# Twelve of the first pass's value tiles on VectorE at the end of the token network, and several steps of the attention order two banks later

## The chip, the cores and the metric

The kernel runs on the 8 cores of one Trainium2 chip, each with two of the sixteen images. A core has TensorE (matrix products), VectorE, ScalarE and GpSimd, and queues that start transfers. The time is the device time of the slowest core, in microseconds (us).

## The reference

What is computed, cut to what matters here:

```python
x = x + windowed_attention(group_norm(x))        # 7x7 windows, 4 heads
x = two_token_mlps(x)                            # layer norms and gelu MLPs, "L1"
t = x as tokens                                  # [16, 3136, 32]
for layer in (L2, L3):
    u = layer_norm(t)
    q, k, v = u @ Wq, u @ Wk, u @ Wv
    t = t + softmax(causal(q @ k.T / sqrt(32))) @ v
    u = layer_norm(t)
    t = t + expert_choice_ffn(u)                 # 16 experts, each takes its 8 best tokens
```

## The kernel before

The kernel has three stages: the window attention, the token network (class `TokenMlps`, which the diff calls the network), and `attention_and_experts`. The last two meet at the change. Tokens of an image are held as 25 tiles of 128 (the last of 64), 32 channels each.

The token network works through ten steps `g` (five chunks of tiles, two layers). VectorE's `post(g)` takes the reciprocal roots of a step (a row of small instructions, `roots`) and calls `finish(g)`, two instructions (L1532, L1537) that write the result. TensorE's `back(g)` may use its bank again after `finish(g - 2)` has released it (`ob_read`). The roots of step 7 also give the layer norm's factors `front.RSTD` of image 0's tiles 0 to 23 (L1561), those of the last two steps (`last_two`) the factor of tile 24.

From these come the *values*, three instructions for a range of tiles, each an elementwise instruction with two inputs in SBUF: `scaled` (L238, RES times RSTD into V), `high` (L244, the same rounded, twice) and `low` (L249, the rest). Before, GpSimd makes all of them for image 0 in the pieces `V_PARTS` = tiles 0 to 3, 4 to 11, 12 to 23, and 24, the first three once `ob_read` tells that `finish(7)` has begun its second instruction, the last after `finish(8)`'s first. TensorE then runs a few filler matmuls and six items (L1640 turns a block of four value tiles, needing the first piece for block 0 and the second for blocks 1 and 2; L1649 makes a block of queries); ScalarE copies each (L1717, L1721) and VectorE completes the queries (L1591). The block of instructions ends when all engines are through, and the attention block begins.

The attention block has four *passes*: two layers by two images. A pass has 84 banks of scores, and 85 banks of maxima that have to be there before the scores of their block of 512 queries. One list, `WORK`, gives the order for every engine: each step has a time counted in score banks, and the list is sorted by that time halved (so in pairs of banks) and then by kind (`RANK`). Each engine walks through the list, does its own part of each step and waits for what the step needs. TensorE writes into a ring of seven banks, and a bank has to be read before it is written again. The kinds that matter: `score` (TensorE L846, exponential on ScalarE L1004, for diagonal banks a mask on GpSimd L710), `max` (TensorE L863, VectorE L1171), `pv` (TensorE L941, a batch of up to 12 score banks times V), `final`, `vT` (L893, values turned, copied by ScalarE L1024), `q` (L901, then ScalarE L1032 and VectorE L1206), and for the next pass's layer norm `res` (mean, centred rows and sum of squares: GpSimd for image 1 in the first layer, VectorE later), `rs` (two ScalarE instructions, L992 and L995) and `vr` (the three value instructions, GpSimd). The experts of a pass (`ffn` steps, `FFN` gives their times) run under the next pass: among them `merge`, then `kept` (TensorE L781, waiting for VectorE's L1068; then eight or nine VectorE instructions), `gate_exp` and so on.

`values_at(p)` is the time, from the start of the pass before, at which the values of pass `p` are begun (1 for pass 1, 50 for passes 2 and 3), and `VALUES_TO_MAX` the least distance from there to the pass's first maximum.

Of the kernel before, what the change touches and what calls it, by code (L numbers as in the profile page):

```python
# [347 lines left out]
def attention_and_experts(nc, m, k, weights, experts, front, out):  # L348
# [74 lines left out]
    def ffn_base(p):  # L423
        return (p + 1) * PER

    FFN = {"xt0": 8, "xt1": 15, "lg": 17, "top": 19, "merge": 22, "kept": 25, "gate_exp": 28, "pick": 30, "total": 31,
           "wt": 32, "pool": 34, "mean": 37, "hidden": 39, "second": 41, "back": 44, "out0": 47, "out1": 48}
# [7 lines left out]
    VALUES_TO_MAX = 14  # L435
# [39 lines left out]
    for p in range(PASSES):  # L475
# [5 lines left out]
        for f in range(NJ):  # L481
            if p == 0:
                at = min(max_time(max_at(0, f)) - 8, 2 * f - 20)
            elif p == 1:
                at = (p - 1) * PER + (4, 12, 20, 28, 38, 48, 58)[f]
                at = min((x[0] for x in BATCHES), key=lambda t: abs(t - at))
            else:
                at = (p - 1) * PER + values_at(p) + (9, 11, 14, 16, 19, 21, 22)[f]
            if p or f >= front.MOVED:
                timed += [(at, ("vT", p, f)), (at + (4 if p < NB else 3), ("q", p, f))]  # L490
        if p:
            at = (p - 1) * PER + values_at(p)
            if p < NB:
                for part, x in enumerate((0, 6)):
                    timed += [(at - 29, ("res", p, part)), (at - 11, ("rs", p, part)), (at - 9 + x, ("vr", p, part))]
            else:
                for part, res in enumerate((0, 5, 10)):
                    timed += [(at + res, ("res", p, part)), (at + res + 3, ("rs", p, part)), (at + res + 3, ("vr", p, part))]
# [743 lines left out]
class TokenMlps:  # L1242
# [235 lines left out]
    def run(self, front, weights):  # L1478
# [19 lines left out]
        with ExitStack() as ctx:  # L1498
# [19 lines left out]
            ob_full, ob_read, next_in = sem("ob_full"), sem("ob_read"), sem("next_in")  # L1518
# [5 lines left out]
            with nc.Block() as block:  # L1524
                @block.vector
                def _(dve):
                    def finish(g, first):
# [13 lines left out]
                    def post(g):  # L1541
# [18 lines left out]
                        if g in ROOTS:  # L1560
                            nc.vector.tensor_copy(front.RSTD[:, 0, t0:t1], RT[:, w:w + t1 - t0])  # L1561
                        finish(g, 0)
                        if 0 < g <= NQ:
                            self.times(dve, 2 + g, a2, b2, w)

# [158 lines left out]
                def _(pool):  # L1724
                    made = [0]

                    def values(a, b):
                        for part in (front.scaled, front.high, front.low):

                            made[0] += 1  # L1730
                            part(nc.gpsimd, 0, a, b).then_inc(front.value_step, 1)
                            pool.wait_ge(front.value_step, made[0])
# [5 lines left out]
                    pool.wait_ge(ob_read, NG - 2)  # L1738
                    for part in V_PARTS[:-1]:
                        values(*part)  # L1740
# [968 lines left out]
```

## Time and profile before

| | |
|---|---|
| median of 3 runs | 627.25 us (627.08 to 628.23) |
| the profiled execution, its own time | 628.32 us |
| its span, slowest core (core 4) | 626.6 us |
| spans of the eight cores | 620.2 to 626.6 us |
| TensorE, VectorE, ScalarE, GpSimd busy on core 4 | 89%, 75%, 60%, 28% |
| mean granted clock of TensorE, all cores | 0.949 to 0.959 |

The span runs from a core's first to its last instruction; the time of an execution also has what lies around it. TensorE has two clock levels, 2.4 GHz (1.00 in the tables) and 1.2 GHz (0.50). Names such as `attn_r` are tiles of the program, L893 is a line of the kernel.

### The profile page before, as it was taken

To read this page: it belongs to the slowest core of one execution; us is meant where nothing else is said; L and a number is where in the kernel's file an instruction comes from. 1 tells how busy PE (TensorE), PEld (TensorE's weight loads), DVE (VectorE), ACT (ScalarE), POOL (GpSimd) and SP (SyncE) were. 2 spreads that over 40 slices of the span, in tenths; PEclk is the share of its full clock that TensorE was granted. 3 is DMA by queue.
4 is the path that set the end of the run, shared out by engine and by line. 5 is a ranking of instruction groups with operands and counts; after the bars stand their busy time and mean duration, and the time that the engine had idled before them with its cause. 6 is when DMAs were issued, how large, how long until landed. Compare 5 with 4: busy or idle time off the path is not lost.

```text
span 626.6 us, 15534 instructions; the slowest of 8 cores (620.2 to 626.6 us)
## 1 busy us (share of the span) xinstructions
PE 560.6 (89%) x6044; PEld 422.0 (67%) x6044; DVE 467.8 (75%) x1134; ACT 374.2 (60%) x772; POOL 173.8 (28%) x329
## 2 busy tenths in 40 slices
PE   5899998988999579998998997899997899999966
PEld 4776766767756357776785876786675787677824
DVE  8758999787768878875788774788777678876341
ACT  6549888685566335667656464656565656576621
POOL 7723333300111785111241104252002452100110
PEclk9999999899999886999999797899899899999996
DMA  7200000000000000000000000000000000000101
GB/s 142 94 2 3 2 3 2 3 2 3 1 1 2 0 2 1 2 1 3 2 1 2 2 1 2 3 1 1 2 2 1 2 3 1 1 3 2 28 1 26
DMA packets 29120, 5.61 MB, mean 9 GB/s; under 512 B 28152, under 2 KB 28312, under 8 KB 29048
## 3 DMA queue, kind: packets, MB, share of 16 engines
q1 hardware_dynamic: 29048, 4.62, 4.8%
q8 instruction: 48, 0.79, 0.5%
q14 instruction: 24, 0.20, 0.1%
HBM read 2.26 MB, written 0.80 MB: 5 GB/s over the span
## 4 chain that ended last, share of the span: by engine, by line
PE 40%; DVE 17%; POOL 3%; issue 2%; ACT 1%; SPq 0%; DMA 0%; ACTq 0%; DVEq 0%; POOLq 0%
PE attn_r L941 13%; DVE attn_mx L1171 10%; PE attn_r L846 10%; PE attn_r L863 8%; PE attn_r L912 2%; PE attn_r L830 2%; DVE attn_qT L1206 1%; PE attn_r L893 1%; PE attn_r L773 1%; PE attn_r L854 1%; PE attn_sm L817 1%; PE attn_sm L811 1%; POOL attn_half L654 1%; ACT attn_hi L1032 0%; POOL attn_vr L249 0%
## 5 line engine op out<-in xcount | busy, mean ns | idle before, releaser
L1171 DVE TENSOR_REDUCE attn_mx<-attn_r 128x1 f32<-128x512 f32 (+4 forms) x336 | 190.4, 624 | 27.9 <-PE attn_r L863 26.1
L1004 ACT ACTIVATE attn_e<-attn_r 128x512 f32<-128x512 f32 (+2 forms) x336 | 169.3, 576 | 60.8 <-PE attn_r L846 59.8
L846 PE MATMUL attn_r<-attn_qT,attn_vT 128*128 128x512 f32 (+4 forms) x436 | 123.6, 383 | 8.7 <-DVE attn_mx L1171 3.7
L863 PE MATMUL attn_r<-attn_vT,attn_qT 128*128 128x512 f32 (+3 forms) x436 | 122.3, 382 | 6.4 <-DVE attn_qT L1206 4.7
L863 PEld LDWEIGHTS attn_r<-attn_vT,attn_qT 128*128 128x128 f32 x436 | 75.7, 201 | 28.7 <-DVE attn_mx L1171 9.9
L941 PE MATMUL attn_r<-attn_e,attn_v 128*32 128x128 f32 (+1 forms) x2600 | 91.4, 284 | 0.2
L846 PEld LDWEIGHTS attn_r<-attn_qT,attn_vT 128*128 128x128 f32 x436 | 71.6, 195 | 28.4 <-DVE attn_mx L1171 9.5
L941 PEld LDWEIGHTS attn_r<-attn_e,attn_v 128*32 128x32 f32 x2600 | 79.9, 116 | 15.0 <-DVE attn_mx L1171 7.1
L710 POOL TENSOR_SCALAR_AFFINE_SELECT attn_e<-attn_e 128x128 f32<-128x128 f32 (+2 forms) x76 | 24.6, 329 | 117.7 <-ACT attn_e L1004 115.7
L717 POOL TENSOR_TENSOR T<-T,attn_ot 128x128 f32<-128x128 f32 (+1 forms) x28 | 12.0, 429 | 140.1 <-DVE attn_ot L1229 140.1
L1949 POOL TENSOR_SCALAR win_xw<-win_xr,win_mv,win_rs 32x343 f32<-32x343 f32 (+7 forms) x42 | 31.4, 763 | 63.2 <-PE win_yp L2120 54.8
L1015 ACT COPY attn_o<-attn_r 128x128 f32<-128x128 f32 (+1 forms) x28 | 7.2, 258 | 50.1 <-PE attn_r L941 50.1
L2177 ACT COPY win_mq<-win_pq 32x392 f32<-32x392 f32 x64 | 30.7, 480 | 1.6 <-PE win_pk L1990 0.7
L1997 PE MATMUL win_sl<-win_mq,win_xw 128*64 128x196 f32 x256 | 24.5, 332 | 2.9 <-DMA win_mq<-win_nmt 2.9
L1997 PE MATMUL win_mx<-win_mk,win_xw 128*64 128x196 f32 x256 | 25.1, 338 | 2.0 <-ACT win_mk L2184 1.9
L1024 ACT CAST attn_vT<-attn_r 128x512 fp32r<-128x512 f32 (+1 forms) x25 | 13.2, 531 | 22.2 <-PE attn_r L893 22.2
L1171 DVE TENSOR_REDUCE attn_mt<-attn_r 64x1 f32<-64x512 f32 (+1 forms) x28 | 16.9, 613 | 12.4 <-PE attn_r L863 12.2
L1997 PEld LDWEIGHTS win_mx<-win_mk,win_xw 128*64 128x64 f32 x256 | 19.7, 140 | 5.4 <-issue 3.9
L2190 ACT ACTIVATE win_exq<-win_exq 128x784 f32<-128x784 f32 x16 | 13.7, 857 | 16.0 <-DVE win_exq L2310 15.8
L1227 DVE RECIPROCAL attn_rd<-attn_r 128x4 f32<-128x4 f32 (+1 forms) x28 | 5.0, 177 | 24.5 <-PE attn_r L912 24.3
L2243 ACT COPY win_yb<-win_yp 64x512 f32<-64x512 f32 x32 | 18.5, 578 | 7.3 <-PE win_yp L2120 6.8
L2299 DVE COPY win_mk<-win_pk 32x392 f32<-32x392 f32 x32 | 18.2, 567 | 6.3 <-PE win_pk L1990 5.8
(418 smaller groups left out, 954.4 us busy)
## 6 DMA issues: line engine op xcount, KB each, us to landing
attn_qT<-attn_nm SPq DMA_DIRECT2D x96, 0.5 KB, 2.0
win_mq<-win_zero SPq DMA_DIRECT2D x1, 784.0 KB, 8.9
T<-in_x SPq DMA_DIRECT2D x2, 384.0 KB, 4.2
win_mk<-win_zero SPq DMA_DIRECT2D x1, 588.0 KB, 5.4
L2f_wide<-in_L_wide SPq DMA_DIRECT2D x1, 544.5 KB, 4.9
L3f_wide<-in_L_wide SPq DMA_DIRECT2D x1, 544.5 KB, 4.6
win_mq<-win_nmt SPq DMA_DIRECT2D x32, 3.1 KB, 1.7
out<-T SPq DMA_DIRECT2D x2, 256.0 KB, 3.2
```

The costliest lines, as they stand in the source:

```text
L710: nc.gpsimd.affine_select(out=e, in_=e, compare_op=ALU.is_ge, fill=0.0, base=0, pattern=pattern, channel_multiplier=-1).then_inc(mask_done, 1)
L846: last = nc.tensor.matmul(bank_of(x)[:, o:o + c1 - c0], VT[:, p % 2, u * P:(u + 1) * P], QT_[:, p % 2, j * QB + c0:j * QB + c1], start=Tru ...
L863: return nc.tensor.matmul(bank_of(x)[:, o:o + c1 - c0], QT_[:, p % 2, q0:q0 + P], VT[:, p % 2, c0:c1], start=start, stop=stop)
L941: last = nc.tensor.matmul(bank[C * i:C * i + C, 0:b - a], V[0:r, p % 2, u, :], E[0:r, n % RE, o + a:o + b], start=u == same[0], stop=u == ...
L1004: nc.scalar.activation(E[0:r, n % RE, 0:w], bank_of(x)[0:r, 0:w], ACT.Exp).then_inc(exp_done, 1)
L1171: return nc.vector.tensor_reduce(to, frm, AX.X, ALU.max)
L1949: last = engine.tensor_scalar(dst, s, MV[:, img, 0:1], RS[:, img:img + 1], ALU.subtract, ALU.mult)
L1997: last = nc.tensor.matmul(bank[half * SLOT:(half + 1) * SLOT, c0:c0 + HK], window(n, 2 * p + half), buf[:, slot, half, p].rearrange("p h c ...
L2177: last = nc.scalar.copy(MQ[XROW:KR, q_slot(n), :, :, h, :], PQ[h * C:(h + 1) * C, 0:NW * K].rearrange("p (w f c) -> p f w c", f=2, c=K))
L2190: nc.scalar.activation(EXQ[:], EXQ[:], ACT.Exp).then_inc(exq_done, 1)
L2243: last = nc.scalar.copy(YB[r, n % 2, :, :, half, :].rearrange("p a h c -> p (a h) c"), YP[r, :].rearrange("p (a c) -> p a c", c=C))
L2299: last = nc.vector.tensor_copy(MK[XROW:KR, k_slot(n), :, :, h, :], PK[h * C:(h + 1) * C, 0:NW * K].rearrange("p (w f c) -> p f w c", f=2, ...
```

## The change

The first two of the four pieces are no longer GpSimd's: VectorE makes pieces 0 to 3 and 4 to 11 in `post(7)`, right after it has copied the factors and ahead of `finish(7)`, waiting for itself after each instruction; GpSimd makes pieces 12 to 23 and 24, the former as soon as the factors are there (`front_root`). In the order of the attention block, `rs` and `vr` of image 1's second part (pass 1) go from -10 and -2 to -1 and 3; `kept` goes from 25 to 27; `vT` and `q` of passes 2 and 3 go one or two banks later, and by two goes the earliest time of their first maximum. `gate_exp` and `mean` move by one.

```diff
--- before.py
+++ after.py
@@ -423,8 +423,8 @@
     def ffn_base(p):
         return (p + 1) * PER
 
-    FFN = {"xt0": 8, "xt1": 15, "lg": 17, "top": 19, "merge": 22, "kept": 25, "gate_exp": 28, "pick": 30, "total": 31,
-           "wt": 32, "pool": 34, "mean": 37, "hidden": 39, "second": 41, "back": 44, "out0": 47, "out1": 48}
+    FFN = {"xt0": 8, "xt1": 15, "lg": 17, "top": 19, "merge": 22, "kept": 27, "gate_exp": 29, "pick": 30, "total": 31,
+           "wt": 32, "pool": 34, "mean": 36, "hidden": 39, "second": 41, "back": 44, "out0": 47, "out1": 48}
 
     def values_at(p):
 
@@ -432,7 +432,7 @@
             return 1
         return ffn_base(p - NB) + FFN["out1"] + 2 - (p - 1) * PER
 
-    VALUES_TO_MAX = 14
+    VALUES_TO_MAX = 16
 
 
     MAX_TIMES = []
@@ -485,14 +485,14 @@
                 at = (p - 1) * PER + (4, 12, 20, 28, 38, 48, 58)[f]
                 at = min((x[0] for x in BATCHES), key=lambda t: abs(t - at))
             else:
-                at = (p - 1) * PER + values_at(p) + (9, 11, 14, 16, 19, 21, 22)[f]
+                at = (p - 1) * PER + values_at(p) + (11, 13, 15, 18, 20, 22, 24)[f]
             if p or f >= front.MOVED:
                 timed += [(at, ("vT", p, f)), (at + (4 if p < NB else 3), ("q", p, f))]
         if p:
             at = (p - 1) * PER + values_at(p)
             if p < NB:
-                for part, x in enumerate((0, 6)):
-                    timed += [(at - 29, ("res", p, part)), (at - 11, ("rs", p, part)), (at - 9 + x, ("vr", p, part))]
+                for part, (rs, vr) in enumerate(((-10, -8), (-1, 3))):
+                    timed += [(at - 29, ("res", p, part)), (rs, ("rs", p, part)), (vr, ("vr", p, part))]
             else:
                 for part, res in enumerate((0, 5, 10)):
                     timed += [(at + res, ("res", p, part)), (at + res + 3, ("rs", p, part)), (at + res + 3, ("vr", p, part))]
@@ -1515,7 +1515,8 @@
             U = pb("u", [P, 512])
             OB = [pb(f"ob{i}", [P, 512]) for i in range(2)]
 
-            ob_full, ob_read, next_in = sem("ob_full"), sem("ob_read"), sem("next_in")
+            ob_full, ob_read, next_in, front_root, rest_step = (sem("ob_full"), sem("ob_read"), sem("next_in"),
+                                                                sem("front_root"), sem("rest_step"))
             first_full, v_turned, q_high, q_made = sem("first_full"), sem("v_turned"), sem("q_high"), sem("q_made")
 
             def item_bank(i):
@@ -1524,6 +1525,8 @@
             with nc.Block() as block:
                 @block.vector
                 def _(dve):
+                    made = [0]
+
                     def finish(g, first):
 
                         q, i = STEPS[g]
@@ -1558,10 +1561,20 @@
                             for n, (a3, b3) in enumerate((CHUNKS[2], (CHUNKS[3][0], GROUPS)), 1):
                                 self.times(dve, n, a3, b3, w + (a3 - a2) * LANES)
                         if g in ROOTS:
-                            nc.vector.tensor_copy(front.RSTD[:, 0, t0:t1], RT[:, w:w + t1 - t0])
+                            nc.vector.tensor_copy(front.RSTD[:, 0, t0:t1], RT[:, w:w + t1 - t0]).then_inc(front_root, 1)
+                            dve.wait_ge(front_root, 1)
+                            for part in V_PARTS[:2]:
+                                values(*part)
                         finish(g, 0)
                         if 0 < g <= NQ:
                             self.times(dve, 2 + g, a2, b2, w)
+
+                    def values(a, b):
+                        for part in (front.scaled, front.high, front.low):
+
+                            made[0] += 1
+                            part(nc.vector, 0, a, b).then_inc(front.value_step, 1)
+                            dve.wait_ge(front.value_step, made[0])
 
                     def last_two():
 
@@ -1728,16 +1741,15 @@
                         for part in (front.scaled, front.high, front.low):
 
                             made[0] += 1
-                            part(nc.gpsimd, 0, a, b).then_inc(front.value_step, 1)
-                            pool.wait_ge(front.value_step, made[0])
+                            part(nc.gpsimd, 0, a, b).then_inc(rest_step, 1)
+                            pool.wait_ge(rest_step, made[0])
 
                     for g in range(1, NG):
                         if g > 2:
                             pool.wait_ge(ob_full, g - 1)
                         self.square_z(pool, g)
-                    pool.wait_ge(ob_read, NG - 2)
-                    for part in V_PARTS[:-1]:
-                        values(*part)
+                    pool.wait_ge(front_root, 1)
+                    values(*V_PARTS[2])
                     pool.wait_ge(ob_read, NG - 1)
                     values(*V_PARTS[-1])
 
```

## Rows read from the trace of the kernel before

**Rows 1.** Cores: span from first to last instruction, mean granted TensorE clock.

```profile
core 2: 620.6 us, clock 0.953
core 4: 626.6 us, clock 0.952
```

**Rows 2.** The page: shares of the chain of work that ended last.

```profile
PE 40%; DVE 17%; POOL 3%; issue 2%; ACT 1%; SPq 0%; DMA 0%; ACTq 0%; DVEq 0%; POOLq 0%
```

**Rows 3.** TensorE's waits in attention: for whom, us in total, times, longest.

```profile
PE attn_r L893 <- POOL attn_vr L249: 4.7, 2, 2.3
PE attn_sm L781 <- DVE attn_ffn_keep L1068: 4.0, 4, 1.2
```

**Rows 4.** Timeline at the network's end: start, us, engine, line, count, idle before.

```profile
207.61 0.18 DVE L1561 COPY attn_rstd<-mlp_rt 128x24 f32<-128x24 f32 x1
208.28 0.56 DVE L1537 TENSOR_TENSOR T<-mlp_x,mlp_weights 128x384 f32<-128x384 f32 x1
208.30 0.71 PE L1627 MATMUL mlp_ob<-mlp_backb,mlp_z 128*128 128x128 f32 x4 [1.61 <-DVE mlp_x L1532]
209.22 1.14 PE L1600 MATMUL mlp_h<-ident 128*128 128x128 f32 x8
211.56 0.88 DVE L1322 SCALAR_TENSOR_TENSOR mlp_rt<-mlp_tm,mlp_rt 128x17 f32<-128x17 f32 x1
213.83 0.66 PE L1640 MATMUL mlp_h<-ident_r,attn_vr 128*128 128x128 f32 x4 [2.54 <-POOL attn_vr L249]
213.85 0.85 POOL L238 TENSOR_TENSOR attn_v<-attn_res,attn_rstd 128x372 f32<-128x372 f32 x1
214.57 0.42 DVE L1537 TENSOR_TENSOR T<-mlp_x,mlp_weights 128x256 f32<-128x256 f32 x1
214.78 1.52 POOL L244 TENSOR_TENSOR attn_vr<-attn_res,attn_rstd 128x744 fp32r<-128x744 f32 x1
215.49 1.08 DVE L1537 TENSOR_TENSOR T<-mlp_x,mlp_weights 128x256 f32<-128x256 f32 x1
216.37 1.88 POOL L249 TENSOR_TENSOR attn_vr<-attn_v,attn_vr 128x768 fp32r<-128x768 f32 x1
216.61 2.20 DVE L1591 SCALAR_TENSOR_TENSOR attn_qT<-attn_hi,lo_q,mlp_h 128x512 fp32r<-128x512 f32 x3
219.01 0.32 POOL L249 TENSOR_TENSOR attn_vr<-attn_v,attn_vr 128x64 fp32r<-128x64 f32 x1
```

**Rows 5.** Stretch, length, busy (x) of the five engines, granted clock, DMA share, GB/s.

```profile
216.00:220.00 4.00, 1.21 (x4) 0.47 (x3) 2.82 (x5) 1.69 (x4) 3.18 (x6) 0.50 0.00 0
```

**Rows 6.** Timeline of the opening of attention.

```profile
230.38 0.40 PE L901 MATMUL attn_r<-attn_vT,L2a_A 128*128 128x512 f32 x1
232.73 0.31 ACT L992 ACTIVATE attn_lnv<-attn_var,attn_eps 128x13 f32<-128x13 f32 x1 [3.71 <-POOL attn_var L667]
233.79 0.75 DVE L1206 SCALAR_TENSOR_TENSOR attn_qT<-attn_hi,lo_q,attn_r 128x512 fp32r<-128x512 f32 x1 [2.60 <-ACT attn_hi L1032]
```

**Rows 7.** Timelines around the kept step: core 4 (two rows), then core 2.

```profile
344.22 0.68 PE L781 MATMUL attn_sm<-attn_ffn_keep,to_lanes 16*128 16x65 f32 x2 [1.19 <-DVE attn_ffn_keep L1068]
346.73 4.83 PE L941 MATMUL attn_r<-attn_e,attn_v 128*32 128x128 f32 x84
...
342.32 2.83 PE L941 MATMUL attn_r<-attn_e,attn_v 128*32 128x128 f32 x84
```

**Rows 8.** Timeline where the values of pass 2 are due.

```profile
382.61 3.02 ACT L1004 ACTIVATE attn_e<-attn_r 128x512 f32<-128x512 f32 x6
383.24 0.50 PE L846 MATMUL attn_r<-attn_qT,attn_vT 128*128 128x512 f32 x1 [1.40 <-ACT attn_e L1004]
386.08 1.09 PE L893 MATMUL attn_r<-ident_r,attn_vr 128*128 128x128 f32 x4 [2.35 <-POOL attn_vr L249]
388.32 0.60 POOL L238 TENSOR_TENSOR attn_v<-attn_res,attn_rstd 128x248 f32<-128x248 f32 x1 [2.13 <-ACT attn_rstd L995]
388.38 4.06 PE L941 MATMUL attn_r<-attn_e,attn_v 128*32 128x128 f32 x80
```

## The prediction

> **What bounds the kernel now.** I read the spans of the cores first [rows 1]: the time is that of core 4 (626.6 us), while core 2 needs 620.6. The chain that ended last [rows 2] is mostly TensorE, then VectorE, in the attention block, and GpSimd has 3%. So an edit counts where TensorE is kept waiting. The waits of TensorE [rows 3] name two that the diff touches: `attn_r` L893 for GpSimd's values (4.7 us in two waits, one where pass 2 opens and one where pass 3 does), and the kept matmul L781 for VectorE (four waits of 1.2 us; the fourth is the last pass, whose order does not change). Then I read two seams in order of time: the network's end, where the twelve tiles move [rows 4, 5], and the opening of attention [rows 6]; and the two steps that move [rows 7, 8].
>
> **The network's end.** Before, GpSimd starts the values once VectorE's `finish(7)` has released it, and ends with the piece for tile 24 at 219.01 + 0.32 = 219.33; VectorE's last q ends at 216.61 + 2.20 = 218.81 [rows 4]. The two engines end together, so taking work off GpSimd gains nothing unless VectorE has room, and VectorE has none: it works through this whole stretch.
>
> Added to VectorE are six instructions of 124, 248, 256, 248, 496 and 512 elements, put ahead of `finish(7)`. VectorE's rows with two SBUF inputs give 0.56 us for 384 elements and 0.42 for 256 [rows 4], so about 1.1 ns an element and 0.14 fixed: 0.28, 0.41, 0.42, 0.41, 0.67, 0.69, in all 2.88 us. GpSimd keeps tiles 12 to 23: 0.85, 1.52 and 1.88 us [rows 4].
>
> Both engines now start at the same signal, 207.61 + 0.18 = 207.8, and every one of the nine instructions reads two SBUF tensors. Rows of before show what that does. VectorE's L1322, on 17 elements, takes 0.88 us from 211.56, though 124 elements should cost it 0.28: the rest is GpSimd, which is at work on its own L244 until 212.4. L1537 on 256 elements takes 1.08 us from 215.49 where its twin at 214.57 takes 0.42; it ends 0.27 after GpSimd's L244 (216.30) [rows 4]. So I let the engines take turns: a held VectorE instruction ends its streaming time (its cost less 0.14) after the other's end, and a held GpSimd one saves about 0.17. From 207.85: V 208.1, G 208.75, V 209.0, G 210.3, V 210.6, G 212.25, V 212.5, then two free ones to T = 214.0. The Trainium skill, SBUF — State Buffer, section Who interferes with whom, has it that a VectorE instruction with two SBUF inputs and a GpSimd instruction that reads SBUF block each other fully; by that rule, with no part of the fixed cost hidden, T would be 207.85 + 2.88 + 4.25 = 215.0, one microsecond more. The rows' ends agree with a full block, their remainders with my smaller figure.
>
> After T comes what VectorE did from 207.7 to 216.57, 8.9 us. Five of its instructions stood held there for 2.7 us together (the two in [rows 4] for 0.68 and 0.66), and GpSimd is now done by 212.3, so 6.2 remain: 220.2, and the three q's 2.2: 222.4. TensorE is later still. Its `back(9)` waits for the first half of `finish(7)`, which moves from 208.24 to 214.0 + 0.55 = 214.6. From that release to the end of the filler matmuls took 210.36 - 208.24 = 2.1 us, and from the second value item (213.83) to the last q (218.81) 5.0; the first item adds 0.6: 222.3. But TensorE will have stood idle some 7.5 us by then. Before, idle spells of 1.6 and 2.5 us led to the lower clock (0.50 is 1.2 GHz) in 216 to 220 [rows 5], and so the items are already priced at it; `back(9)` and the fillers are not, which adds about 1.5. I take the block's end at 223.7, **+4.4**. Bounds: without any holding T is 211.0 and the end 219.4 to 221.0 (0 to +1.7); with the whole durations in turn and the low clock, +5.7. I take the upper half, as the holding stands in rows of this very stretch. GpSimd's piece for tile 24 (three instructions, the last 0.32) runs at 219 under VectorE's work: nothing.
>
> **The opening of attention.** ScalarE stands 3.71 us before L992, waiting for GpSimd's variance of the second part of image 1; behind it in its queue stands the high part of q block 4, for which VectorE then waits 2.60 us [rows 6]. The diff moves that root from -10 to -1, by when the variance (232.7) is long there. L901 ends at 230.8, so ScalarE could copy at once, and VectorE's L1206 would start at 231.45 and not at 233.79: -2.35. TensorE's clock would also fall less (its wait was 2.85); VectorE fills the stretch, so this is worth at most 0.7. **-2.7**, bounds -2.0 and -3.6. The moved value part (4.3 us on GpSimd) now goes behind the masks of scores 0 to 2, and is first needed by a vT tile 25 banks later: nothing.
>
> **Kept.** One pair of banks later, TensorE no longer waits 1.19 at L781. It runs on to the pv batch, whose bank is freed by VectorE's next maximum, some 0.6 after the keep step: 0.9 earlier. But VectorE's own kept work (2 us) lay under that batch, and now comes after it, ahead of the next maxima: I find these 0.45 later, and the next batch within 0.2 of before. On a core with full clock this is 0 (-0.9 to +0.45 a pass). On core 4 the wait was followed by the low clock: its batch of 84 matmuls took 4.83 us where core 2's took 2.83 [rows 7], and core 4 came to pass 2's values 41.9 us after L781 (344.22 to 386.08) [rows 7, 8], core 2 38.7 after. If that fall goes, the slowest core gains 3.1. I take half: **-1.5**. Moving gate_exp and mean by one stays inside their pair of banks: nothing.
>
> **Later passes' values, two banks later.** Where pass 2 opens, TensorE waits 1.40 for ScalarE, issues a score at 383.24, then stands 2.35 until GpSimd's values are in, at 386.08; the pv batch behind it runs 388.38 to 392.44 at low clock [rows 8]. In the new order scores 144 and 145 and one maximum come first, then that pv batch, and only then vT. Their banks come free at ScalarE's pace (six exponentials in 3.02 us from 382.61), so the batch can start at 384.6, 3.7 earlier, and end between 387.3 (core 2's batch at full clock took 2.83 us for 84, so 2.7 for 80) and 388.7. What is late next is the second value part: its root no longer stands behind the vT copy in ScalarE's queue, so its first instruction starts at 386.3 and not 388.32, and it lands at 389.4. So vT 1 can start at 389.4 and not at 392.37: -3.0. The first maximum of the pass still waits about 1 us for its q. I take -2.8 for each of two openings, **-5.6**; bounds -1 (the wait only moves) and -5.1 (392.44 to 387.3) each. The maxima's earliest time, two later, moves one maximum by one pair: nothing.
>
> **Sum.** 4.4 - 2.7 - 1.5 - 5.6 = -5.4. The profiled execution took 628.3 (its span 626.6), so 622.9; the median shown is 1.1 lower, 627.25, so **621.9**.
>
> **Rivals.**
> (a) The engines don't hold each other, as L1537 at 214.57 began under GpSimd's L238 (213.85 to 214.70) and took only 0.42 [rows 4]: seam +0.3, time 617.8. Against it are five held rows. Chance 0.15.
> (b) The clock stays up at the pass openings and kept, so pv batches of 4.06 us shrink to 2.7, and the wait behind them is short: some 4 more off, 618. For it: the waits before the fall go; against: the 1.40 stays, and the value part then lands late. 0.10.
> (c) Slower: the wait at vT only moves to the second value part. If this lands at 392.4 or later, each opening gives nothing, and the sum is 4.4 - 2.7 = +1.7, with kept's 0.45 in three passes +3: 629 to 630. Decisive is whether that part's first GpSimd instruction starts before about 389.3; the queue says 386.3. 0.15.
> (d) Seam and gains cancel: seam +5.7, openings -1.5 each: 627. 0.08.
> Forecast: 0.52, its own range 618.5 to 625.
>
> The range from (a) and (b) nearly to (c) is 616.5 to 627.5. Within 0.2% (1.25 us, about what a measurement can tell) 0.08; faster 0.77, slower 0.15.
>
> **What the profile after would show.** VectorE's six value instructions stretched, to above 5 us from first to last, and `finish(7)` about 6 us later; the attention block starting some 4 us later; no 3.71 us wait at L992; no wait at L781 and none for the first vT of passes 2 and 3, but perhaps one of up to 1.2 at the second. I am wrong if the six end by 211, if the seam costs over 6, or if new waits of TensorE over 2 us stand at vT, q or the maxima.

## The result: 0.3% slower, not 0.9% faster

The changed kernel took 629.0 us (median), the kernel before 627.4 us in the runs beside it: ratio 1.0032, 95% interval 1.0018 to 1.0046, so 2.0 us slower. The forecast was 621.9 us, in a range of 616.5 to 627.5. The profiled execution's slowest core is core 1 (span 628.5 us); the spans go from 620.8 to 628.5 us. Below, "before" is core 4 as in [rows 2 to 8], and "after" is core 1. Behind the seam the lines of the network's end have moved: L1561 is now L1564, L1532 L1535, L1537 L1540, L1600 L1613, L1627 L1640, L1640 L1653. The lines of attention kept their numbers.

The chain that ended last, in shares [rows 2]:

```profile
PE 38%; DVE 20%; issue 2%; ACT 2%; DMA 1%; POOL 0%; SPq 0%; DVEq 0%; ACTq 0%
```

GpSimd has left the chain, and VectorE has what it lost. TensorE's waits in attention [rows 3] (whom it waited for: us, times, longest):

```profile
PE attn_r L863 <- DVE attn_qT L1206: 3.7, 7, 1.1
PE attn_r L846 <- ACT attn_e L1004: 3.3, 3, 1.6
PE attn_r L846 <- DVE attn_mx L1171: 2.9, 5, 1.3
PE attn_r L863 <- DVE attn_mx L1171: 2.7, 7, 0.7
...
PE attn_r L941 <- DVE attn_mx L1171: 1.8, 3, 0.6
...
PE attn_sm L781 <- DVE attn_ffn_keep L1068: 0.4, 1, 0.4
```

The 4.7 us at L893 for GpSimd's values are gone. The 4.0 us at L781 were three waits of 1.19 us and one of 0.39 behind the last pass; the three are gone, and the one is what is left. Waits for a query (`attn_qT`) or a maximum (`attn_mx`) are not new, as these rows of before show:

```profile
PE attn_r L863 <- DVE attn_qT L1206: 4.7, 5, 2.8
PE attn_r L846 <- DVE attn_mx L1171: 3.7, 6, 1.3
```

The longest of them, 2.8 us, stood in the opening of attention and is gone. From 244 us on, behind that opening, L863 waited 1.7 us for queries before and waits 3.4 us now. Over all of attention, its waits for maxima grew from 0.8 to 2.7 us, and 1.8 us at L941 are new.

**The network's end** [rows 4], first VectorE's rows, then GpSimd's, then TensorE's, with the idle time before an instruction in brackets:

```profile
206.64 0.18 DVE L1564 COPY attn_rstd<-mlp_rt 128x24 f32<-128x24 f32 x1
206.85 0.29 DVE L238 TENSOR_TENSOR attn_v<-attn_res,attn_rstd 128x124 f32<-128x124 f32 x1
207.18 0.91 DVE L244 TENSOR_TENSOR attn_vr<-attn_res,attn_rstd 128x248 fp32r<-128x248 f32 x1
208.12 1.53 DVE L249 TENSOR_TENSOR attn_vr<-attn_v,attn_vr 128x256 fp32r<-128x256 f32 x1
209.69 1.90 DVE L238 TENSOR_TENSOR attn_v<-attn_res,attn_rstd 128x248 f32<-128x248 f32 x1
...
212.33 0.69 DVE L249 TENSOR_TENSOR attn_vr<-attn_v,attn_vr 128x512 fp32r<-128x512 f32 x1
...
207.89 1.48 POOL L244 TENSOR_TENSOR attn_vr<-attn_res,attn_rstd 128x744 fp32r<-128x744 f32 x1
209.45 1.86 POOL L249 TENSOR_TENSOR attn_vr<-attn_v,attn_vr 128x768 fp32r<-128x768 f32 x1
...
213.67 1.22 PE L1640 MATMUL mlp_ob<-mlp_backb,mlp_z 128*128 128x128 f32 x4 [7.94 <-DVE mlp_x L1535]
```

Read the second and third columns: VectorE's instruction of 248 elements takes 1.90 us where 0.42 would do, and ends 0.3 us behind GpSimd's at 209.45 + 1.86 = 211.31. From 206.85 to 213.02 the six take 6.17 us.

**The opening and the kept step** [rows 6, 7]. ScalarE's second root has no wait any more (it had 3.71), and TensorE reaches the batch of 84 before the kept matmul:

```profile
236.53 0.31 ACT L992 ACTIVATE attn_lnv<-attn_var,attn_eps 128x13 f32<-128x13 f32 x1
...
345.21 2.83 PE L941 MATMUL attn_r<-attn_e,attn_v 128*32 128x128 f32 x84 [0.59 <-DVE attn_mx L1171]
351.71 0.73 PE L863 MATMUL attn_r<-attn_vT,attn_qT 128*128 128x512 f32 x2 [0.70 <-DVE attn_mx L1171]
```

**Where the values of pass 2 are due** [rows 8], and where those of pass 3 are:

```profile
381.18 1.11 PE L846 MATMUL attn_r<-attn_qT,attn_vT 128*128 128x512 f32 x4 [1.57 <-ACT attn_e L1004]
382.86 3.72 PE L941 MATMUL attn_r<-attn_e,attn_v 128*32 128x128 f32 x80
386.50 0.66 PE L893 MATMUL attn_r<-ident_r,attn_vr 128*128 128x128 f32 x4
387.52 0.56 PE L893 MATMUL attn_r<-ident_r,attn_vr 128*128 128x128 f32 x4
391.98 1.56 PE L863 MATMUL attn_r<-attn_vT,attn_qT 128*128 128x128 f32 x7 [0.75 <-DVE attn_qT L1206]
395.52 1.51 PE L863 MATMUL attn_r<-attn_vT,attn_qT 128*128 128x128 f32 x4 [0.70 <-DVE attn_qT L1206]
...
480.05 2.39 PE L941 MATMUL attn_r<-attn_e,attn_v 128*32 128x128 f32 x80
...
488.57 1.97 PE L863 MATMUL attn_r<-attn_vT,attn_qT 128*128 128x128 f32 x7 [1.10 <-DVE attn_qT L1206]
```

GpSimd's second value part of pass 2 in the changed kernel, its first and its last instruction:

```profile
384.11 0.61 POOL L238 TENSOR_TENSOR attn_v<-attn_res,attn_rstd 128x248 f32<-128x248 f32 x1
...
385.89 1.28 POOL L249 TENSOR_TENSOR attn_vr<-attn_v,attn_vr 128x512 fp32r<-128x512 f32 x1
```

And two rows of before, vT 1 of pass 2 and the batch of 80 in pass 3:

```profile
392.37 0.66 PE L893 MATMUL attn_r<-ident_r,attn_vr 128*128 128x128 f32 x4
...
487.48 4.00 PE L941 MATMUL attn_r<-attn_e,attn_v 128*32 128x128 f32 x80
```

Count from the score matmul at the top of each list: vT 1 came 9.1 us after it before (392.37 - 383.24) and comes 6.3 us after it now (387.52 - 381.18). That is the 2.8 us forecast for one opening, and it is really there. Some 4 us further down it is being spent: TensorE waits twice for a query, in both openings (the row at 488.57 is pass 3's first such wait), where before it waited once, 1.02 us in pass 2 and 0.54 in pass 3. In pass 3 the clock then falls: from 488 to 494 us the granted clock was 0.50.

To see how much stays, I use the time between two fixed instructions of VectorE: from the L1229 of query block 3 of the pass before to that of block 4; the opening lies between them. The medians over the eight cores:

| | round the opening of pass 2 | of pass 3 |
|---|---|---|
| before | 27.2 us | 24.5 us |
| after | 25.5 us | 25.9 us |

So pass 2 gains 1.7 us and pass 3 loses 1.4: both together give 0.3 us where the forecast had 5.6. On three cores, pass 3's takes 23.2 us, but the slowest core is not one of them.

### The profile page after: what moved, and what is told of

The parts are those of the page before. It is cut to its first block, busy times and chain, and to the rows that moved or that the text cites. A ratio compares the mean times of both kernels' runs of the same rounds, so it can differ in the third digit from the quotient of the medians.

```text
span 628.5 us, 15531 instructions; the slowest of 8 cores (620.8 to 628.5 us)
## 1 busy us (share of the span) xinstructions
PE 564.0 (90%) x6044; PEld 424.7 (68%) x6044; DVE 471.8 (75%) x1140; ACT 375.4 (60%) x772; POOL 169.7 (27%) x323
## 4 chain that ended last, share of the span: by engine, by line
PE 38%; DVE 20%; issue 2%; ACT 2%; DMA 1%; POOL 0%; SPq 0%; DVEq 0%; ACTq 0%
PE attn_r L941 13%; DVE attn_mx L1171 13%; PE attn_r L846 8%; PE attn_r L863 8%; DVE attn_qT L1206 2%; PE attn_r L912 2%; PE attn_r L830 1%; PE attn_r L893 1%; ACT attn_e L1004 1%; DMA attn_qT<-attn_nm 1%; PE attn_sm L817 1%; PE attn_r L854 1%; PE attn_r L773 1%; PE attn_r L750 1%; PE attn_sm L811 1%
## 5 line engine op out<-in xcount | busy, mean ns | idle before, releaser
L863 PE MATMUL attn_r<-attn_vT,attn_qT 128*128 128x512 f32 (+3 forms) x436 | 123.3, 385 | 7.4 <-DVE attn_qT L1206 3.7
L863 PEld LDWEIGHTS attn_r<-attn_vT,attn_qT 128*128 128x128 f32 x436 | 76.2, 204 | 30.1 <-DVE attn_mx L1171 12.3
L941 PE MATMUL attn_r<-attn_e,attn_v 128*32 128x128 f32 (+1 forms) x2600 | 88.5, 278 | 2.0 <-DVE attn_mx L1171 1.8
L941 PEld LDWEIGHTS attn_r<-attn_e,attn_v 128*32 128x32 f32 x2600 | 77.8, 113 | 16.2 <-DVE attn_mx L1171 8.4
L2009 PE MATMUL win_sl<-win_mq,win_xw 128*64 128x196 f32 x256 | 24.5, 333 | 2.6 <-DMA win_mq<-win_nmt 2.6
```

What stands on the lines that cost most here:

```text
L863: return nc.tensor.matmul(bank_of(x)[:, o:o + c1 - c0], QT_[:, p % 2, q0:q0 + P], VT[:, p % 2, c0:c1], start=start, stop=stop)
L941: last = nc.tensor.matmul(bank[C * i:C * i + C, 0:b - a], V[0:r, p % 2, u, :], E[0:r, n % RE, o + a:o + b], start=u == same[0], stop=u == ...
L2009: last = nc.tensor.matmul(bank[half * SLOT:(half + 1) * SLOT, c0:c0 + HK], window(n, 2 * p + half), buf[:, slot, half, p].rearrange("p h c ...
```

## The experiments

Sixteen kernels, each timed in five rounds against the kernel before. A ratio of 1.001 is 0.63 us. The diffs are against the kernel before, unless another is named.

### The parts of the change one by one

**seam_only**: the changed kernel's network's end with the order of before (the first two pieces on VectorE; `FFN`, `VALUES_TO_MAX`, the offsets of vT, q, `rs` and `vr` untouched).

> Only the network's end as after: VectorE makes twelve tiles, the attention order is that of before. Theory 1 (the two engines hold each other, and finish(7) comes 6 us later): the attention block starts 4.8 us later and nothing gives it back, so 4 to 5.5 us slower than before, near 632. Rival (the cost is swallowed by slack in the attention opening, where GpSimd's variance is awaited anyway): under 2 us slower.

**order_only**: the reverse, all changes of the order, with the values made by GpSimd as before.

> All three changes of the attention order, the values made by GpSimd alone as before. Theory 1 (new waits for q take most of what the moved values give): 2.5 to 4 us faster than before, near 624.5. Rival, the prediction's own sum without the seam: 9.8 us faster, near 617.6.

**image1_only**:

```diff
-                for part, x in enumerate((0, 6)):
-                    timed += [(at - 29, ("res", p, part)), (at - 11, ("rs", p, part)), (at - 9 + x, ("vr", p, part))]
+                for part, (rs, vr) in enumerate(((-10, -8), (-1, 3))):
+                    timed += [(at - 29, ("res", p, part)), (rs, ("rs", p, part)), (vr, ("vr", p, part))]
```

> Only the second part of image 1's factors and values moved (-10 to -1, -2 to 3). Theory 1: VectorE's wait of 2.6 us for the high part of q goes, and TensorE-bound stretches carry it to the end: 2 to 3 us faster, near 625. Rival (it is given back later, as other work catches up): under 0.8 us faster.

**kept_only**: `"kept": 25, "gate_exp": 28` to 27 and 29, `"mean": 37` to 36.

> Only the kept step (and gate_exp, mean) moved. Theory 1 (VectorE's kept work comes out from under the pv batch, the wait is worth no more than that, and what it saves is now and then a fall of the clock): within 1 us of before. The prediction's step: 1.5 us faster.

**later_only**: `VALUES_TO_MAX` 14 to 16, and

```diff
-                at = (p - 1) * PER + values_at(p) + (9, 11, 14, 16, 19, 21, 22)[f]
+                at = (p - 1) * PER + values_at(p) + (11, 13, 15, 18, 20, 22, 24)[f]
```

with q three banks behind its vT, as in both kernels, so q moves too.

> Only vT and q of passes 2 and 3 and the earliest maximum moved, all else as before. Theory 1 (q now stands right ahead of its maxima, TensorE waits for q's copies in place of the values): 0 to 2.5 us faster. The prediction's step: 5.6 us faster. Rival 2 (the openings lose by the lower clock): no faster or slower than before.

| kernel | median us | ratio (95%) | worth | forecast |
|---|---|---|---|---|
| seam_only | 631.1 | 1.0057 (1.0042 to 1.0072) | +3.6 us | +4.4 |
| image1_only | 625.1 | 0.9958 (0.9943 to 0.9974) | -2.6 | -2.7 |
| kept_only | 626.1 | 0.9989 (0.9976 to 1.0001) | -0.7 | -1.5 |
| later_only | 627.6 | 1.0005 (0.9991 to 1.0019) | +0.3 | -5.6 |
| order_only | 625.6 | 0.9962 (0.9946 to 0.9979) | -2.4 | -9.8 |

Three of four steps are within 0.8 us of the forecast. The fourth is 5.9 us off, of an error of 7.1 us. The four add up to 0.6 us, the changed kernel measured 2.0: the difference is within the intervals of five ratios.

### Which piece of the later values fails

**vt_only**: the earliest maximum and vT two later, q left at its old times.

```diff
-    VALUES_TO_MAX = 14
+    VALUES_TO_MAX = 16
...
-                at = (p - 1) * PER + values_at(p) + (9, 11, 14, 16, 19, 21, 22)[f]
+                at = (p - 1) * PER + values_at(p) + (11, 13, 15, 17, 20, 22, 23)[f]
...
-                timed += [(at, ("vT", p, f)), (at + (4 if p < NB else 3), ("q", p, f))]
+                timed += [(at, ("vT", p, f)), (at + (4 if p < NB else (1, 1, 2, 2, 2, 2, 2)[f]), ("q", p, f))]
```

> Order of before, but in passes 2 and 3 only vT goes two banks later; q stays at its old time, so one or two banks behind vT instead of three. Theory 1 (the waits for q ahead of the maxima took the gain): the openings of passes 2 and 3 get shorter by 1 to 2 us each than with q moved too, 2 to 4 us faster than before. Rival (the stretch is bound by ScalarE's and VectorE's copies behind vT, wherever q stands): the same as before within 1 us, and TensorE's wait moves from the maxima to q.

**q_only**: `VALUES_TO_MAX` 16, vT at its old times, the queries two banks later (offsets 5, 5, 4, 5, 4, 4, 5 behind vT).

> The kernel before, with only the queries of passes 2 and 3 moved to the changed kernel's times (two later) and the earliest maximum two later; vT stays where it was. Theory 1, q's delay costs by itself: the wait at the first vT for GpSimd's values stays (2.3 us each) and the waits of TensorE for attn_qT of about 3 us an opening come on top: ratio 1.003 to 1.010 (629 to 633 us). Theory 2, q's delay costs nothing alone, as the maxima have slack while vT stands early, and only both together collide: 0.999 to 1.002.

**gate_only**: `VALUES_TO_MAX` 16 and nothing else. In the list this takes the first maximum of the pass from one pair of banks to the next (from 148 to 150), and with it the mask that its bank begins with (from 146 to 148), and moves nothing more.

> The kernel before, with only the earliest time of the first maximum of passes 2 and 3 two later (16 for 14). Theory 1: nothing that can be measured, 0.998 to 1.002, since it moves one maximum by one pair. Theory 2, the gain of the run with vT moved alone (0.985) came from this and not from vT: 0.985 to 0.992, with the wait at vT shorter though vT did not move.

**after_q_old**: the changed kernel itself, with q back at its old times (offsets as in vt_only).

> The changed kernel whole (its network's end, its openings, its kept, its values and its earliest maxima), with one thing put back: the queries of passes 2 and 3 at the times that they had before, so one or two banks behind their vT and not three (two vT steps come one bank earlier, so that each stays in a pair of banks of its own ahead of its q). Theory 1, the step that failed is that q went later with vT: the openings of passes 2 and 3 now give what they gave with vT moved alone (about 10 us), so the ratio to the kernel before is 1.0032 less 0.015, about 0.988 (618 to 621 us), and TensorE's waits for attn_qT in those openings are under 0.5 us in all. Theory 2, vT's gain needs the seam of before (all engines come to pass 2 otherwise aligned): 0.996 or more (625 us or more), with q waits gone but others in their place.

| | q as before | q two later |
|---|---|---|
| vT as before, maximum later | gate_only 0.9926 (0.9899 to 0.9953) | q_only 1.0077 (1.006 to 1.0095) |
| vT two later, maximum later | vt_only 0.9853 (0.9828 to 0.9879) | later_only 1.0005 (0.9991 to 1.0019) |

after_q_old: 620.1 us, 0.9892 (0.9873 to 0.991).

The table is a sum in itself. From the first row to the second, vT later gives 0.73% in one column and 0.72% in the other, so 4.5 us. From left to right, q later costs 1.51% and 1.52%, so 9.5 us. And gate_only against before is 0.74%, 4.6 us, for one maximum. That last one is neither nothing, as the prediction and theory 1 had it, nor the whole gain of vt_only, as theory 2 had it: it is half. It is half of why vt_only gave 9.2 us where 2 to 4 were expected. A single one of these differences is uncertain by 0.2 to 0.4%, and if the rows agree the columns must agree too, so the 0.01% is one coincidence and more than the intervals promise. The lower row is not quite one kernel twice either: vt_only has vT 3 and vT 6 one bank earlier than later_only. The changed kernel with its queries put back is 8.8 us faster than the changed kernel (1.0032 less 0.9892), which is the proof on the kernel in question. Its opening of pass 2:

```profile
381.06 1.11 PE L846 MATMUL attn_r<-attn_qT,attn_vT 128*128 128x512 f32 x4 [1.55 <-ACT attn_e L1004]
...
396.17 2.83 PE L941 MATMUL attn_r<-attn_e,attn_v 128*32 128x128 f32 x84
```

The batch of 84 starts 15.1 us after the score matmul, where in the changed kernel it starts at 399.91 - 381.18 = 18.7. The table's measure is 21.8 us round the opening of pass 2 and 20.5 round that of pass 3, where the changed kernel has 25.5 and 25.9.

### Why a later query costs so much

Maxima of query block f need q f. In the order of before, q 0 and q 1 stand in pairs 146 and 148, and the first maxima of their blocks in 148 and 152: one pair and two pairs between. gate_only makes it two and two. The changed kernel moves q 0 and q 1 to 148 and 150 and the first maximum to 150, but not the maxima from 152 on: one and one. All later blocks have three pairs or more in every kernel. So the loss should come from the first two queries and from their distance to the maxima (theory A), or from the copies of the other five among busier queues (theory B).

**q01_late** and **q26_late**: gate_only with only the first two queries later (offsets 5, 5, 3, 3, 3, 3, 3 behind vT), and with only the other five (3, 3, 4, 5, 4, 4, 5).

> The kernel before with the earliest maximum two later, and only the queries of blocks 0 and 1 of passes 2 and 3 two banks later. Theory A: all of the loss that all seven gave, ratio 1.005 to 1.010 where the same kernel with no query moved gave 0.9926. Theory B: little of it, 0.993 to 0.997.

> The kernel before with the earliest maximum two later, and only the queries of blocks 2 to 6 of passes 2 and 3 later, at the changed kernel's times. Theory A: as with none moved, 0.991 to 0.995. Theory B: nearly all of the loss, 1.003 to 1.008.

**after_max_later**: the changed kernel with `VALUES_TO_MAX` 19, so the queries stay late and the maxima make room: two pairs and two pairs.

> The changed kernel with only the earliest maximum of passes 2 and 3 three banks later (19 for 16), so the first maxima of blocks 0 and 1 stand two pairs of banks behind their queries and not one. Theory A, the loss is that distance: it comes back, 618 to 622 us, ratio 0.986 to 0.992, like the run with the queries at their old times (0.9892). Theory B, the loss is the later queries' copies among the maxima: nothing comes back, 1.001 to 1.005, or it gets slower as the maxima run late against their scores.

q01_late: 630.7 us, 1.0061 (1.0043 to 1.008). q26_late: 624.0 us, 0.9943 (0.9922 to 0.9964). after_max_later: 623.8 us, 0.9946 (0.9929 to 0.9963).

Against gate_only's 0.9926, the first two queries cost 1.35% (8.5 us), the other five 0.17% (1.1 us, not told from nothing by the intervals). Theory B, the other five by themselves, is out. Which of q 0 and q 1 costs more is open, as no run moved one alone. Restoring the distance by moving the maxima gives 0.86% (5.4 us) back of the 1.40% that moving the queries back gives: less than theory A expected (0.986 to 0.992), so part of it has another price, which the next kernel shows. The mechanism itself can be read in VectorE's timeline of the opening of pass 2. First gate_only, core 0:

```profile
388.94 0.75 DVE L1206 SCALAR_TENSOR_TENSOR attn_qT<-attn_hi,lo_q,attn_r 128x512 fp32r<-128x512 f32 x1 [0.41 <-ACT attn_hi L1032]
389.61 1.27 DVE L1171 TENSOR_REDUCE attn_mt<-attn_r 64x1 f32<-64x512 f32 x2
...
390.99 0.73 DVE L1206 SCALAR_TENSOR_TENSOR attn_qT<-attn_hi,lo_q,attn_r 128x512 fp32r<-128x512 f32 x1
391.65 1.67 DVE L1171 TENSOR_REDUCE attn_mx<-attn_r 128x4 f32<-128x512 f32 x4
```

Then q01_late, core 0:

```profile
388.52 1.27 DVE L1171 TENSOR_REDUCE attn_mt<-attn_r 64x1 f32<-64x512 f32 x2
...
390.67 0.75 DVE L1206 SCALAR_TENSOR_TENSOR attn_qT<-attn_hi,lo_q,attn_r 128x512 fp32r<-128x512 f32 x1 [0.69 <-ACT attn_hi L1032]
392.24 1.68 DVE L1171 TENSOR_REDUCE attn_mx<-attn_r 128x4 f32<-128x512 f32 x4 [0.82 <-PE attn_r L863]
...
395.95 1.68 DVE L1171 TENSOR_REDUCE attn_mx<-attn_r 128x1 f32<-128x128 f32 x4 [0.52 <-PE attn_r L863]
```

And what TensorE and ScalarE do in q01_late, core 0:

```profile
388.17 0.40 PE L901 MATMUL attn_r<-attn_vT,L3a_A 128*128 128x512 f32 x1
...
390.05 0.59 ACT L1032 CAST attn_hi<-attn_r 128x512 fp32r<-128x512 f32 x1
...
391.47 1.41 PE L863 MATMUL attn_r<-attn_vT,attn_qT 128*128 128x128 f32 x7 [0.76 <-DVE attn_qT L1206]
```

With a query early, VectorE copies it while it still has maxima of other blocks to take: query, maxima, query, maxima, with one gap of 0.41 us. With the query late, the chain is in series. The query's product is there at 388.6, its copy on ScalarE starts at 390.05 behind roots and exponentials that stand ahead of it in the queue, VectorE completes it at 390.67 to 391.42, TensorE makes the bank of the maximum at 391.47, VectorE starts on that at 392.24. VectorE idles 0.69, 0.82 and 0.52 us, 2.0 in all, and the end of the opening comes 1.9 us later on the median core (26.9 us for 25.0 by the measure above, and in pass 3 26.2 for 24.5).

These two openings hold only a part of the 8.5 us. Two more measures by L1229, which runs once for each block of a pass, show where the rest is: both openings with what follows them (from block 3 to block 6 of passes 1 and 2, added up), and the stretches of the kept steps that run under pass 2 (block 0 to 2) and under pass 3 (block 0 to 3). Medians over the eight cores of one execution of each kernel, in us (in vt_only the kept stretch under pass 2, and in later_only the one under pass 3, take 1.5 us less than the median on half of the cores and 1.5 more on the others):

| kernel | both openings | kept under pass 2 | kept under pass 3 |
|---|---|---|---|
| before | 94.9 | 22.2 | 42.3 |
| gate_only | 92.6 | 20.7 | 42.3 |
| q26_late | 92.8 | 20.7 | 42.3 |
| q01_late | 96.3 | 22.2 | 43.9 |
| q_only | 99.6 | 20.7 | 42.3 |
| vt_only | 86.3 | 22.2 | 42.3 |
| later_only | 95.0 | 20.7 | 43.8 |
| after | 95.5 | 21.2 | 42.8 |
| after_q_old | 86.2 | 21.2 | 42.8 |
| after_max_later | 90.5 | 21.2 | 44.3 |

On the changed kernel the openings hold the whole effect: 9.3 us between after and after_q_old, where 8.8 were measured. From gate_only to q01_late they hold 3.7 us; 3.1 more arise in the two kept stretches, where the diff moves nothing (last section), and the rest is open. Of gate_only's own gain of 4.6 us the openings hold 2.3, all of it in that of pass 2, and the kept stretch under pass 2 another 1.5. The openings do not add up as the ratios did, either: later queries cost 7.0 us in them with vT as before and 8.7 with vT later, and once the first two queries are late the other five cost 3.3 more (q_only beside q01_late), which q26_late alone does not show. So the direction of each step is shown, while the neat sum of the ratios is in part luck.

### How much distance is enough, and the best version

**best**: the kernel before (its network's end, its kept) with the two edits that gain: image1_only's and vt_only's. **best_max_later**: the same with `VALUES_TO_MAX` 18.

> The kernel before with its own network's end and kept, and two changes: image 1's second root and values later as in the changed kernel, and vT of passes 2 and 3 two later with q at its old times. Theory 1, the two act at different places and add up: 0.9958 times 0.9853 = 0.981, about 615.3 us. Theory 2, the first only shifts where the clock falls and the second takes the same gain: 0.984 to 0.986, no better than vT alone (617 us).

> The best version so far (image 1's second part later, vT two later, queries old; 0.9815) with the earliest maximum another two banks later (18), which moves block 0's first maxima one pair further from their query. By both theories little is left to gain, as that version's trace has no wait for a query's copy at block 0: 0.980 to 0.983. A gain of more than 0.2% would say that the maxima's waits for the queries' copies were not all gone.

best: 615.6 us, 0.9815 (0.9796 to 0.9834), 11.6 us faster than before; the product of its two parts, 0.9958 and 0.9853, is 0.9811. Its two openings take 20.5 us each on most cores. best_max_later: 618.8 us, 0.9873 (0.985 to 0.9897), 3.6 us worse than best, where no change was expected (0.980 to 0.983). So the maxima's own lateness costs too, 0.58%; the edit moves all three maxima of block 0 and three of block 1 to a later pair. Added to the 0.9892 of after_q_old it makes 0.995, close to what after_max_later measured (0.9946), though that one moves the maxima by three banks and not two. At the opening of pass 2, TensorE's waits in best_max_later, core 0:

```profile
PE attn_r L901 <- ACT attn_vT L1024: 1.0, 2, 0.8
PE attn_r L941 <- DVE attn_mx L1171: 0.5, 1, 0.5
```

In best, the first is 0.2 us and the second is absent. Of the three distances tried for block 0, two pairs did best: with one pair TensorE and VectorE stand for the query; with three, the copies of vT and the maxima are what TensorE stands for, 1.3 us more at this opening.

### The seam: what the two engines cost each other

**in_turn** and **finish_first**, both against seam_only: in the first, GpSimd waits until VectorE's six instructions are done; in the second, `finish(7)` stands ahead of VectorE's values.

```diff
-                    pool.wait_ge(front_root, 1)
+                    pool.wait_ge(front.value_step, 6)
                     values(*V_PARTS[2])
```

> Seam as in seam_only, but GpSimd begins its tiles 12 to 23 only when VectorE is through with its six instructions. Theory 1 (mutual holding): the six take 2.9 us together instead of 6.2, finish(7) comes 3.2 us earlier than in seam_only, and GpSimd's three now hold VectorE's roots, as they did before; the attention block starts 1 to 3 us later than before, time 628.5 to 630. Rival (the lengths of the six are the engine's own on this data, no holding): still 6.2 us, and later still by the lost overlap.

```diff
-                            for part in V_PARTS[:2]:
-                                values(*part)
                         finish(g, 0)
+                        if g in ROOTS:
+                            for part in V_PARTS[:2]:
+                                values(*part)
```

> Seam as in seam_only (attention order of before), but VectorE does finish(7) first and then its twelve tiles. Theory 1 (half of the seam's cost is TensorE's 7.9 us of idle time behind finish(7) and the low clock after it): the attention block starts 2 to 3 us later than before instead of 4.8, time 629 to 630. Rival (the two engines' mutual holding is the whole cost): 4 to 4.8 us later as in seam_only.

in_turn: 627.8 us, 1.0022 (1.0003 to 1.004). finish_first: 629.4 us, 1.0044 (1.0027 to 1.0061). VectorE in in_turn, core 7:

```profile
206.04 0.42 DVE L244 TENSOR_TENSOR attn_vr<-attn_res,attn_rstd 128x248 fp32r<-128x248 f32 x1
206.49 0.43 DVE L249 TENSOR_TENSOR attn_vr<-attn_v,attn_vr 128x256 fp32r<-128x256 f32 x1
206.95 0.42 DVE L238 TENSOR_TENSOR attn_v<-attn_res,attn_rstd 128x248 f32<-128x248 f32 x1
...
210.37 1.08 DVE L230 SCALAR_TENSOR_TENSOR attn_res<-attn_mean,T 128x32 f32<-128x32 f32 x1
```

The same instructions that took 0.91, 1.53 and 1.90 us take 0.42, 0.43 and 0.42; the six are through in 3.1 us, not 6.2, and the attention block begins 1.7 us later than before, not 4.8, counted from the copy of the factors (finish_first: 2.4). The last row shows that the holding has moved and not gone: an instruction on 32 elements takes 1.08 us once GpSimd is at work. To start the engines one behind the other, which gives GpSimd the later start, is 0.35% (2.2 us) better than to start them together; in_turn and finish_first are not told apart. None of the three beats the network's end of before.

## Why the prediction was wrong

- **What bounds the kernel**: right. The two waits for GpSimd's values and those of the kept step went when their causes went [rows 3]. One reading was off: of the four waits at L781 three had 1.2 us, and the fourth, of the last pass, 0.39.
- **The seam, +4.4**: right in mechanism and nearly in size. End of the six instructions: 6.15 us after the copy's end by the forecast, 6.2 us measured. TensorE's idle time: 7.5 us forecast, 7.94 measured. Start of the block, counted from the copy: +4.4 forecast, +4.8 measured; in time of the kernel +3.6 us (seam_only). It rested on rows of before that showed held instructions, though no row showed VectorE making values. The Trainium skill, SBUF — State Buffer, section Who interferes with whom, says that a VectorE instruction with two inputs in SBUF contends with a GpSimd instruction that reads SBUF, and calls such contention "an exclusive lock"; seam_only beside in_turn agrees, as only GpSimd's start differs between 6.2 and 3.1 us for the six. Rival (a), no holding, is out.
- **The opening, -2.7**: right, -2.6 us in image1_only. In the changed kernel the milestone moves by 2.6 us (the block starts 4.8 later, the first L1229 comes 2.2 later, counted from the copy); in image1_only it comes 1.7 us earlier, and the interval of its ratio (1 us to either side) takes in the rest.
- **Kept, -1.5**: sign right, -0.7 us, and that is not told from nothing (interval to 1.0001). Its wait left L781, as forecast, and came back as 0.59 us ahead of the batch and 0.70 at a maximum. The half of 3.1 us that I took for the slowest core's clock was too much.
- **Later passes' values, -5.6**: the step that failed; later_only measured +0.3. It has three pieces. The other two than vT were dismissed in a sentence each.
  - *vT later*: right in its mechanism, and worth -4.5 us. The batch of 80 now runs where TensorE stood. The moment of vT 1 came out by luck, though (6.2 us behind the score matmul by the forecast, 6.3 measured). The forecast has it wait for the second value part. But vT 1 turns tiles 4 to 7, and the kernel makes the values of passes 2 and 3 in the parts 0 to 7, 8 to 15 and 16 to 24, so vT 1 needs only the first. The second part landed as forecast (385.89 + 1.28 = 387.17, 6.0 us behind the score matmul), and vT 1 came behind other matmuls without a wait.
  - *"The first maximum of the pass still waits about 1 us for its q"*: the order moves q with vT but keeps the maxima from 152 on where they are. So q 1 has one pair left of its two, and q 0 one pair where the later maximum alone would have given it two. The later queries cost 9.5 us, not 0; q 0 and q 1 alone cost 8.5 (q01_late), of which 3.7 lie in the openings.
  - *"The maxima's earliest time, two later, moves one maximum by one pair: nothing"*: it does move one maximum by one pair, and alone that gave 4.6 us. This maximum had waited 1.02 us for its query in the opening of pass 2, and that opening got 2.2 us shorter; pass 3's, where it had waited 0.54, did not. That the end of this wait is the cause is argued and not shown, as the mask moves along.

  The three sizes, -4.5 - 4.6 + 9.5 = +0.4, are differences between the same four kernels, so it is no check of them that they give later_only's +0.3.
- **The rivals**: the time fell into what rival (c) forecast (629 to 630), but not by its mechanism, which is luck. The second value part did not make TensorE wait, and at vT 1 it could not. The wait had moved to q, which the last paragraph of the prediction names as a sign of being wrong and gave no price. Of rival (b) a little is seen: the batch of 80 took 3.72 us in pass 2, where it had 4.06 [rows 8], and 2.39 us in pass 3, where it had 4.00. But the clock fell later in that opening, after the wait for the query. Rival (d)'s terms with kept's -1.5 give 625.8 us and not 627.

The mistake of method is this. I followed the steps that the diff moves, each to its own wait, and did not lay the moved step beside the first use of what it makes. For vT that use is far off, for q 0 and q 1 it is one or two pairs of banks off, and in q01_late it took 2.9 us from the end of a query's product (388.57) to the first matmul that uses it (391.47).

## What to carry to other kernels

When a producer is moved in a fixed order of work, write down for each of its products the distance to the first consumer, before and after, in the unit of the list; here the path from TensorE over ScalarE and VectorE back to TensorE wanted the old distance back, and one pair less for the first two queries cost 8.5 us, 3.7 of them in the openings themselves. Move what waits for late data, and only that: vT with the first maximum gave 9.2 us, and with q moved along as well nothing was left. At the seam, the two engines that read the same memory did better started one behind the other than together (by 0.35%), though it cost GpSimd its head start.

## What was not expected of the hardware

The same wait is not always followed by the low clock. At the kept step that runs under pass 2 nothing is moved between before and gate_only, and TensorE waits as long in both. Before, core 0:

```profile
441.15 0.43 PE L781 MATMUL attn_sm<-attn_ffn_keep,to_lanes 16*128 16x65 f32 x2 [1.19 <-DVE attn_ffn_keep L1068]
443.31 3.66 PE L941 MATMUL attn_r<-attn_e,attn_v 128*32 128x128 f32 x84
...
440.00:444.00 4.00, 2.85 (x23) 2.09 (x27) 3.76 (x18) 0.87 (x2) 0.70 (x2) 0.71 0.02 4
```

gate_only, core 0:

```profile
437.66 0.43 PE L781 MATMUL attn_sm<-attn_ffn_keep,to_lanes 16*128 16x65 f32 x2 [1.18 <-DVE attn_ffn_keep L1068]
439.10 2.83 PE L941 MATMUL attn_r<-attn_e,attn_v 128*32 128x128 f32 x84
...
436.00:440.00 4.00, 2.82 (x42) 1.94 (x44) 3.83 (x15) 1.03 (x3) 1.00 (x3) 1.00 0.02 6
```

The last row of each fence has the form of [rows 5]: the granted clock was 0.71 from 440 to 444 us before and 1.00 from 436 to 440 us in gate_only. Of the 4.1 us by which the median core's span is shorter in gate_only (617.2 us for 621.3), 1.5 arise here, some 45 us behind the only step that was moved. All eight cores of each kernel's profiled execution agree: this stretch takes 22.2 or 22.3 us before and in q01_late, and 20.7 us in gate_only and q26_late. What decides it stays open: the instructions are the same, their place in time is not. The same stall of 1.2 us was thus followed by 1.5 us more in one kernel than in the other, and an edit's worth can't be read from the stage of the edit alone.
